# Two state-space layers on one core: scan operands cut into two halves on separate row groups of TensorE, tokens in raster order, and the second layer's dt and u stored part by part

## The chip, the cores and the metric

The kernel runs on one core of a Trainium2 chip. The metric is the device time of one execution in microseconds (us), lower is better. TensorE is called PE, VectorE DVE, ScalarE ACT, GpSimd POOL and SyncE SP; SP issues every DMA of this kernel, in the order of its program.

## The reference

Eight images of 96 channels and 48 x 48 pixels go through two layers. Each projects to 192 channels, applies a 3 x 3 depthwise convolution and SiLU, and forms for every token (pixel) a step width dt (192 values), a vector B and a vector C (16 values each). Then comes a recurrence over tokens for 192 channels x 16 states:

```
def step(h, inp):
    xt, dt, Bt, Ct = inp
    A_bar = jnp.exp(dt[:, :, None] * A)
    h = A_bar * h + dt[:, :, None] * Bt[:, None, :] * xt[:, :, None]
    y = jnp.einsum('bdn,bn->bd', h, Ct)
    return (h, y)
```

The first layer runs it four times, along rows and along columns (sequences of 48 tokens), forward and reversed, then merges, gates and projects back. The second layer runs it once over all 2304 tokens of an image (there A also depends on the channel), then normalizes, gates, projects and adds the result of an instance norm to its input.

## The kernel before, in words

Seven blocks run in series, each with its own SBUF tiles, PSUM tiles and semaphores: a first projection (`p1`), the row scan (`row`), the column scan (`col`), the merge (`merge`), the second projection (`p2`), the long scan (`seq`) and the norm (`norm`). Each engine has its own program in each block. A block walks over 48 tiles of 384 tokens; `pipeline` writes the first two trips out and loops over the rest, and `s.at(lag)` gives the tile that a step handles.

**Projection.** Per token it writes one record of 1296 bf16 values to `rec_dram`: dt, u = dt*x and B, each split into three bf16 parts whose sum is the f32 value (`PARTS` = 3, `REC` = 400 values a part), and six copies of B's parts (`NCOMBO` = 6, 96 values). A tile of 8 image rows by 48 columns lies on the 128 partitions as three patches of 8 rows by 16 columns, so SP stores it in three DMAs of 8x16x1296 (L232).

**Scan.** A tile is 8 sequences of 48 tokens. SBUF partitions 0 to 47 of `rows[par]` take u (six products of parts, 8 sequences each), partitions 48 to 71 take dt (three parts), all 48 tokens along the free axis; `b_diag[par]` takes B on the diagonal blocks, so that a matmul of `b_diag` with `rows` gives dt*B*x for 8 sequences x 16 states on 128 partitions, and `spread` with `rows` gives dt on them. There are two such sets (`par`). SP's step for a tile waits until PE is done with the set (`c_built`, `filled`, L516 and L517) and issues 18 DMAs: six of u (L521), three of dt (L523), eight of B (L525), one of C (`c_raw`, L526). After them it stores y of the tile three before (L532: six DMAs in row and col, three in seq). PE's step for a tile waits for all 18. Per half of the channels (96) it fills PSUM banks `p_fill` alternately with dt (L574, two matmuls of 384 columns) and with dt*B*x (L578, eight of 96 columns), 8 tokens at a time. ACT makes `decay` = exp(A*dt) (L676) and copies `drive` (L681); DVE runs the recurrence (L766: two scans of 4704 elements per half tile in row and col; in seq it also multiplies by A, L723, and scans in thirds, L742); POOL builds `c_diag` from C (L550); PE reduces over states into `p_y` (L591, L606); ACT copies y out.

**Merge and norm** read the y of a tile in three DMAs, one per patch of 8 x 16 tokens (L851, L1077).

Of the kernel before, what the change touches and what calls it, by code (L numbers as in the profile page):

```python
# [29 lines left out]
TOK = HH * WW  # L30
# [18 lines left out]
ROW_DT = NCOMBO * SEQ  # L49
# [64 lines left out]
def project_block(nc, ctx, tag, first_block, x_pad, weights, consts, scratch, to_zero=()):  # L114
# [22 lines left out]
    x_var = sb("x_var", [CM + 1, 2, 3, SUBS, (SEQ + 2) * 16])  # L137
# [27 lines left out]
    sp_step = sem("sp_step")  # L165
    dt_done = sem("dt_done")
# [11 lines left out]
    C_DMAS = 2 if first_block else 1  # L178
    DEPTH = 6
# [5 lines left out]
    def _(sp):  # L185
# [18 lines left out]
        def step(s):  # L204
# [35 lines left out]
        for s in rec_stored:  # L240
            sp.wait_ge(s, 16 * SUBS * (TILES // 3))

    @block.tensor
    def _(pe):
# [7 lines left out]
        def step(s):  # L252
# [23 lines left out]
            if at := s.at(1):  # L276
# [4 lines left out]
                for sub in range(SUBS):  # L281
                    for tap in range(TAPS):
                        dy, dx = divmod(tap, 3)
                        rows = CM + 1 if tap == BIAS_TAP else CM
                        patch = x_var[0:rows, k % 2, dx, sub, dy * 16:dy * 16 + 128]
# [6 lines left out]
    def _(act):  # L292
        def step(s):
            if at := s.at(3):
# [10 lines left out]
                ct = p_sel[0:NS, :, CT]  # L305
                if first_block:
                    act.activation(c_cols[:, k % 3, :].rearrange("p (s c r) -> p s c r", s=SUBS, r=SEQ),
                                   ct.rearrange("p s (r c) -> p s c r", r=SEQ), ACT.Copy)
                act.activation(c_rows[:, k % 3, :].rearrange("p (r s c) -> p s r c", s=SUBS, r=SEQ),
                               ct.rearrange("p s (r c) -> p s r c", r=SEQ), ACT.Copy).then_inc(sel_copied, 1)  # L310
# [7 lines left out]
            if at := s.at(0):  # L318
# [4 lines left out]
                for dx in range(3):  # L323
                    a = act.activation(x_var[0:CM, k % 2, dx].rearrange("c s (r w) -> c s r w", w=16),
                                       xp[:, k % 2, :].rearrange("c (r w) -> c r w", w=PADDED)[:, :, dx:dx + WW].rearrange("c r (s w) -> c s r w", w=16),
                                       ACT.Copy)
# [7 lines left out]
            if at := s.at(4):  # L334
                g, k, b = at
                act.wait_ge(u_done, g + 1)
                if since(g, 3):
                    act.wait_ge(rec_stored[k % 3], 16 * SUBS * (2 * b + k // 3))
# [18 lines left out]
    def _(dve):  # L357
        dve.memset(w_sel[:], 0.0).then_inc(ones_set, 1)
        dve.memset(x_var[CM:].rearrange("c a b s e -> c (a b s e)"), 1.0).then_inc(ones_set, 1)
# [53 lines left out]
def scan_block(nc, ctx, tag, kind, a_log, consts, scratch, y_out, first_dir, operands):  # L413
# [20 lines left out]
    rows, b_diag, c_diag = operands["rows"], operands["b_diag"], operands["c_diag"]  # L434
# [32 lines left out]
    LOADS = NCOMBO + PARTS + SEQ + 1  # L467
# [3 lines left out]
    def tokens(b, k):  # L471

        rec = scratch["rec"]
        if kind == "row":
            return rec.rearrange("(b k s t) e -> b k s t e", b=IMAGES, k=CHUNKS, s=SEQ)[b, k]
        if kind == "col":
            return rec.rearrange("(b t k s) e -> b k s t e", b=IMAGES, k=CHUNKS, s=SEQ)[b, k]
        return rec.rearrange("(s b k t) e -> b k s t e", s=IMAGES, b=8, k=CHUNKS)[b, k]
# [9 lines left out]
    def u_view(b, k, part, lo):  # L488
        return tokens(b, k)[:, :, part * REC + lo:part * REC + lo + DI]

    def b_view(b, k, s):
        return tokens(b, k)[s, :, PARTS * REC:].rearrange("t (q n) -> q t n", q=NCOMBO)
# [12 lines left out]
    def _(sp):  # L505
# [6 lines left out]
        def step(s):  # L512
            if at := s.at(0):
# [44 lines left out]
    def _(pe):  # L558
# [3 lines left out]
        def fill(q, h, par, n):  # L562

            bank = p_fill[n % RING]
            t0 = (n // 2) * GROUP
# [5 lines left out]
            if n % 2 == 0:  # L571
                for half in range(2):
                    ts = slice(t0 + half * GROUP // 2, t0 + (half + 1) * GROUP // 2)
                    mm = pe.matmul(bank[:, half, 0:HD * GROUP // 2].rearrange("p (t c) -> p t c", c=HD), spread[:], rows[par][:, ts, ch], start=True, stop=True)  # L574
# [64 lines left out]
    def _(act):  # L639
# [8 lines left out]
        def place_of(tile, n):  # L648
            t0 = 1 + (n // 2) * GROUP
            return tile[:, :, t0:t0 + GROUP].rearrange("p c (g t) -> p c g t", g=2)  # L650
# [735 lines left out]
```

## Time and profile before

| | |
|---|---|
| time of 3 runs | median 8048.64 us (8044.72 to 8049.98) |
| profiled execution | 8057.45 us, span 8055.6 us, mean granted clock 0.869 |
| stages, us from the span's start | p1 0, row 718, col 2715, merge 4709, p2 5331, seq 6055, norm 7610 |
| busy | PE 6139.5 us (76%), DVE 6158.6 us (76%), ACT 4396.3 us, POOL 3376.9 us |

The profile is of one execution. The shares are means over stages with different limits, so the stage has to be read, not the whole. PE's granted clock is given as a share of 2.4 GHz. DMA issues stand on SP's queue with the time that SP spent on each; a DMA issue counts as no engine's busy time.

### The profile page before, as it was taken

The page shows a single profiled execution, that of the slowest core. Times are in us where ns is not written, and L with a number is a line of the kernel's source. Part 1 is how long each engine was busy: PE and PEld are TensorE (multiplying, and loading weights), DVE is VectorE, ACT ScalarE, POOL GpSimd, SP SyncE. Part 2 cuts the span into 40 slices and gives each one's busy share as a digit, 9 for nine tenths or more (in the row PEclk, how much of TensorE's full clock was granted, in tenths as well). Part 3 has the DMA queues.
Part 4 walks back from the last instruction along what each step waited for, and adds up shares of the span by engine and source line. Part 5 has one row for each costly group of instructions (what it writes and reads, how often), then busy time and mean ns, then how long its engine had stood idle before and what let it go on. Part 6 is the DMA issues. An engine that isn't in the chain of part 4 may idle for free. (4 is left out here: it accounts for less than half of the span.)

```text
span 8055.6 us, 173926 instructions
## 1 busy us (share of the span) xinstructions
PE 6139.5 (76%) x70280; PEld 4240.7 (53%) x70280; DVE 6158.6 (76%) x2272; ACT 4396.3 (55%) x5963; POOL 3376.9 (42%) x1460
## 2 busy tenths in 40 slices
PE   9995777777777577777777779989985666666687
PEld 8884555555555355555555545568872333333343
DVE  2334999999999799999999943323337999999754
ACT  6775555555555455555555511137765666666465
POOL 2112977878778488787787710001110000000001
PEclk9997888888888888888888889999997777777798
DMA  3444444444444344444444445523335555555353
GB/s 87 113 114 79 52 51 54 50 51 52 52 51 53 38 50 53 52 53 52 51 53 52 53 121 167 169 83 113 107 109 56 55 55 55 54 56 54 58 130 98
DMA packets 1184778, 585.50 MB, mean 73 GB/s; under 512 B 948849, under 2 KB 1126337, under 8 KB 1181825
## 3 DMA queue, kind: packets, MB, share of 16 engines
q1 hardware_dynamic: 1184128, 575.98, 42.7%
q8 instruction: 513, 8.40, 0.5%
q14 instruction: 137, 1.11, 0.1%
HBM read 363.16 MB, written 212.94 MB: 72 GB/s over the span
## 5 line engine op out<-in xcount | busy, mean ns | idle before, releaser
L766 DVE TENSOR_TENSOR_SCAN row_state<-row_decay,row_drive 128x4704 f32<-128x4704 f32 x192 | 1913.8, 10039 | 67.3 <-ACT row_drive L681 39.4
L766 DVE TENSOR_TENSOR_SCAN col_state<-col_decay,col_drive 128x4704 f32<-128x4704 f32 x192 | 1913.7, 10040 | 65.1 <-ACT col_drive L681 37.0
L550 POOL TENSOR_TENSOR c_diag<-col_c_raw,col_mask 128x96 f32<-128x96 f32 x192 | 1527.5, 7985 | 467.5 <-PE col_p_y L591 352.1
L550 POOL TENSOR_TENSOR c_diag<-row_c_raw,row_mask 128x96 f32<-128x96 f32 x192 | 1523.2, 7962 | 437.7 <-PE row_p_y L591 364.4
L591 PE MATMUL row_p_y<-row_state,c_diag 128*32 128x96 f32 x18432 | 920.6, 353 | 463.3 <-DVE row_state L766 261.1
L591 PE MATMUL col_p_y<-col_state,c_diag 128*32 128x96 f32 x18432 | 922.4, 353 | 455.1 <-DVE col_state L766 279.9
L676 ACT ACTIVATE row_decay<-row_p_fill,row_neg_a 128x768 f32<-128x768 f32 x576 | 558.4, 969 | 916.2 <-PE row_p_fill L574 654.1
L676 ACT ACTIVATE col_decay<-col_p_fill,col_neg_a 128x768 f32<-128x768 f32 x576 | 558.7, 970 | 914.4 <-PE col_p_fill L574 659.0
L742 DVE TENSOR_TENSOR_SCAN seq_inputs<-seq_decay,seq_inputs 128x1568 f32<-128x1568 f32 x288 | 983.7, 3416 | 3.2
L591 PEld LDWEIGHTS row_p_y<-row_state,c_diag 128*32 128x32 f32 x18432 | 638.5, 131 | 588.0 <-DVE row_state L766 270.0
L591 PEld LDWEIGHTS col_p_y<-col_state,c_diag 128*32 128x32 f32 x18432 | 637.7, 131 | 582.2 <-DVE col_state L766 289.0
L286 PE MATMUL p_p_conv<-p_w_conv,p_x_var 96*128 96x192 f32 (+1 forms) x5184 | 864.6, 327 | 20.3 <-DVE p_w_conv L366 20.3
L286 PEld LDWEIGHTS p_p_conv<-p_w_conv,p_x_var 96*128 96x128 f32 (+1 forms) x5184 | 846.3, 191 | 20.8 <-issue 17.6
L681 ACT ACTIVATE seq_inputs<-seq_p_fill 128x768 f32<-128x768 f32 x576 | 498.9, 866 | 376.1 <-PE seq_p_fill L578 292.7
L578 PE MATMUL seq_p_fill<-rows,b_diag 128*128 128x96 bf16 x4608 | 363.1, 234 | 442.1 <-DVE seq_decay L723 440.4
L550 POOL TENSOR_TENSOR c_diag<-seq_c_raw,seq_mask 128x96 f32<-128x96 f32 x192 | 82.8, 459 | 1436.1 <-PE seq_p_y L606 1364.4
L405 POOL TENSOR_TENSOR p_rec<-p_rec,p_zero 128x48 bf16<-128x48 bf16 (+2 forms) x864 | 177.2, 241 | 1199.8 <-DVE p_rec L387 1199.8
L578 PEld LDWEIGHTS seq_p_fill<-rows,b_diag 128*128 128x128 bf16 x4608 | 290.9, 113 | 658.0 <-DVE seq_decay L723 622.6
L684 ACT ACTIVATE seq_decay<-seq_decay 128x768 f32<-128x768 f32 x576 | 526.4, 914 | 172.8 <-DVE seq_decay L723 161.0
L723 DVE TENSOR_TENSOR seq_decay<-seq_p_fill,seq_neg_a 128x768 f32<-128x768 f32 x576 | 520.9, 944 | 46.9 <-PE seq_p_fill L574 33.2
L681 ACT ACTIVATE row_drive<-row_p_fill 128x768 f32<-128x768 f32 x576 | 497.3, 863 | 0.0
L681 ACT ACTIVATE col_drive<-col_p_fill 128x768 f32<-128x768 f32 x576 | 497.2, 863 | 0.0
(126 smaller groups left out, 8074.3 us busy)
## 6 DMA issues: line engine op xcount, KB each, us to landing
rows<-rec_dram SPq DMA_DIRECT2D x1296, 144.0 KB
rec_dram<-p_rec SPq DMA_DIRECT2D x288, 324.0 KB
merge_y_in<-y_dram SPq DMA_DIRECT2D x144, 384.0 KB
xact_dram<-p_x_cm SPq DMA_DIRECT2D x96, 288.0 KB, 6.0
y_dram<-row_y_sb SPq DMA_DIRECT2D x288, 96.0 KB, 2.2
y_dram<-col_y_sb SPq DMA_DIRECT2D x288, 96.0 KB, 2.2
b_diag<-rec_dram SPq DMA_DIRECT2D x1152, 9.0 KB
merge_xact<-xact_dram SPq DMA_DIRECT2D x96, 192.0 KB
```

Of the source, the lines that this page charges most:

```text
L286: mm = pe.matmul(p_conv[:, sub, 0:DI], patch, w_conv[0:rows, tap, :], start=(tap == 0), stop=(tap == TAPS - 1))
L405: c = pool.tensor_tensor(rec[:, k % 3, sub, lo:lo + n_q * NS].rearrange("p (q n) -> p q n", n=NS), rec[:, k % 3, sub, p * REC + 2 * DI:(p ...
L550: c = pool.tensor_tensor(c_diag[k][:, j::4, j * SEQ:(j + 1) * SEQ], c_raw[k][:, j::4].unsqueeze(2).broadcast_to([128, STEPS // 4, SEQ]), m ...
L578: mm = pe.matmul(bank[:, half, col * HD:(col + 1) * HD], b_diag[par][:, t0 + t, :], rows[par][:, t0 + t, ch], start=True, stop=True)
L591: mm = pe.matmul(p_y[d][32 * col:32 * col + 32, one * HD:(one + 1) * HD], c_diag[par][:, t, :], state[d][:, :, 1 + t], start=(j == 0), sto ...
L676: act.activation(place_of(decay[h], n), pieces(p_fill[n % RING]), ACT.Exp, scale=neg_a[:, 0:1]).then_inc(decay_out, 1)
L681: act.activation(place_of(to, n), pieces(p_fill[n % RING]), ACT.Copy).then_inc(drive_out, 1)
L684: act.activation(place_of(decay[h], n), place_of(decay[h], n), ACT.Exp).then_inc(decay_done, 1)
L723: dve.tensor_tensor(dst, src, by, ALU.mult).then_inc(decay_out, 1)
L742: v = dve.tensor_tensor_scan(tile, flat(decay[h][:, third * HD // 3:(third + 1) * HD // 3, :]), tile, 0.0, ALU.mult, ALU.add)
L766: dve.tensor_tensor_scan(flat(state[d][:])[:, way], flat(decay[h][:])[:, way], flat(drive[h][:])[:, way], 0.0, ALU.mult, ALU.add).then_inc ...
```

## The change

- **Operands in halves.** The 48 tokens of a tile are cut into two halves of 24, which lie on different partitions: `dt_rows` (one tile for both sets, at partition 32*par + 64*half, three parts of 8), `u_rows[par]` and `b_diag[par]` (at 64*half, 48 rows each). The free axis is half as long. SP's 17 loads of u, dt and B become 34 of half the size, dt first; with C there are 35.
- **Matmuls** keep their number, their columns and their order, but each uses only the rows of its half (24 rows for dt, 48 for u), and in a fill of dt*B*x the two halves alternate. A group of 8 tokens is now 4 of the first half and 4 of the second, and `decay`, `drive` and `inputs` are written in two runs of 4.
- **Raster order.** A tile's 384 tokens lie on the partitions in the order of the image, three groups of 128, so `rec_dram` is stored by one DMA of 128x3x1296 in p1, and merge and norm read y in one DMA instead of three. The ACT instructions around them lose their strided views. In p1, `c_cols` is now copied from `c_rows` after a wait (`c_step`).
- **Second layer.** p2 stores no `rec_dram` but `b_seq`, and one array for each part of `dt_seq` and of `u_seq`, in seven DMAs. In the seq scan the 24 tokens of a half are then one run of 4608 bf16 values per sequence.
- POOL no longer zeroes `rows` ahead of p1.

```diff
+    def dt_base(par, half):
+        return 32 * par + 64 * half
...
+    def dt_view(b, k, part):
+        if carried:
+            return tokens(scratch["dt_seq"][part], b, k)
+        return tokens(scratch["rec"], b, k)[:, :, part * REC:part * REC + DI]
...
-                for q, n_q, _ in B_COPIES:
-                    for part in range(n_q):
-                        sp.dma_start(rows[par][(q + part) * SEQ:(q + part + 1) * SEQ], u_view(b, k, part, DI)).then_inc(done, 16)
-                for part in range(PARTS):
-                    sp.dma_start(rows[par][ROW_DT + part * SEQ:ROW_DT + (part + 1) * SEQ], u_view(b, k, part, 0)).then_inc(done, 16)
-                for s_ in range(SEQ):
-                    sp.dma_start(b_diag[par][s_:ROW_DT:SEQ, :, s_ * NS:(s_ + 1) * NS], b_view(b, k, s_)).then_inc(done, 16)
+                for half in range(2):
+                    ts = slice(half * HALF, (half + 1) * HALF)
+                    for part in range(PARTS):
+                        at_ = dt_base(par, half) + part * SEQ
+                        sp.dma_start(dt_rows[at_:at_ + SEQ], dt_view(b, k, part)[:, ts]).then_inc(done, 16)
+                    for q, n_q, _ in B_COPIES:
+                        for part in range(n_q):
+                            at_ = U_BASE * half + (q + part) * SEQ
+                            sp.dma_start(u_rows[par][at_:at_ + SEQ], u_view(b, k, part)[:, ts]).then_inc(done, 16)
+                    for s_ in range(SEQ):
+                        at_ = U_BASE * half + s_
+                        sp.dma_start(b_diag[par][at_:at_ + NCOMBO * SEQ - SEQ + 1:SEQ, :, s_ * NS:(s_ + 1) * NS], b_view(b, k, s_, ts)).then_inc(done, 16)
                 sp.dma_start(c_raw[par][:], c_view(b, k)).then_inc(done, 16)
...
                 for d in range(DIRS):
+                    sp.wait_ge(a_ready, 2)
                     sp.wait_ge(y_copied[d], i + 1 if carried else 2 * i + 2)
...
-                for t in range(GROUP):
-                    half, col = divmod(t, GROUP // 2)
-                    mm = pe.matmul(bank[:, half, col * HD:(col + 1) * HD], b_diag[par][:, t0 + t, :],
-                                   rows[par][:, t0 + t, ch], start=True, stop=True)
+                for t in range(GROUP // 2):
+                    for half in range(2):
+                        k_rows = slice(U_BASE * half, U_BASE * half + NCOMBO * SEQ)
+                        mm = pe.matmul(bank[:, half, t * HD:(t + 1) * HD], b_diag[par][k_rows, t0 + t, :],
+                                       u_rows[par][k_rows, t0 + t, ch], start=True, stop=True)
...
-                for sub in range(SUBS):
-                    to = scratch["rec"].rearrange("(b k r c) e -> b k r c e", b=IMAGES, k=CHUNKS, r=SEQ)[b, k, :, sub * 16:sub * 16 + 16]
-                    sp.dma_start(to, rec[:, k % 3, sub, :]).then_inc(rec_stored[k % 3], 16)
...
+                if first_block:
+                    sp.dma_start(chunk(scratch["rec"]), rec[:, k % 3]).then_inc(rec_stored[k % 3], 16)
+                else:
+                    sp.dma_start(chunk(scratch["b_seq"]), rec[:, k % 3, :, PARTS * REC:]).then_inc(rec_stored[k % 3], 16)
+                    for part in range(PARTS):
+                        for name, lo in (("dt_seq", 0), ("u_seq", DI)):
+                            sp.dma_start(chunk(scratch[name][part]), rec[:, k % 3, :, part * REC + lo:part * REC + lo + DI]).then_inc(rec_stored[k % 3], 16)
...
-                for sub in range(SUBS):
-                    sp.dma_start(y_in[:, r, sub, :], y_of[b, k, sub]).then_inc(done, 16)
+                y_of = scratch["y_seq"].rearrange("(b k s p) e -> b k p s e", b=IMAGES, k=CHUNKS, s=SUBS)
+                sp.dma_start(y_in[:, r], y_of[b, k]).then_inc(done, 16)
```

SP's queue in the seq scan, one tile in the written-out part, before: the loads of a tile and then the store of an older y (`seq_y_sb`). Each row is a line, what is written from what, the shape, and how many in a row.

```order
L521 DMA rows<-rec_dram 8x48x192 x6
L523 DMA rows<-rec_dram 8x48x192 x3
L525 DMA b_diag<-rec_dram 6x48x16 x8
L526 DMA seq_c_raw<-c_seq_dram 128x48
L532 DMA y_seq_dram<-seq_y_sb_0 16x8x192 x3
```

The same place in the change:

```order
L547 DMA dt_rows<-dt_seq_dram 8x4608 x3
L551 DMA u_rows<-u_seq_dram 8x4608 x6
L554 DMA b_diag<-b_seq_dram 6x24x16 x8
L547 DMA dt_rows<-dt_seq_dram 8x4608 x3
L551 DMA u_rows<-u_seq_dram 8x4608 x6
L554 DMA b_diag<-b_seq_dram 6x24x16 x8
L555 DMA seq_c_raw<-c_seq_dram 128x48
L562 DMA y_seq_dram<-seq_y_sb_0 16x8x192 x3
```

The first group of loads is now followed by eight B loads before the second group of loads begins; C and the store of y stand behind all of them. In row and col the same order holds, with loads of 8x24x192 from `rec_dram` and six stores of y.

SP's queue in p2, one tile: the load of the input, the stores of the activated convolution, of C and of the records, before.

```order
L214 DMA xact_dram<-p_x_cm 96x2x384
L224 DMA c_seq_dram<-p_c_rows 16x8x48
L232 DMA rec_dram<-p_rec 8x16x1296 x3
L214 DMA xact_dram<-p_x_cm 96x2x384
L224 DMA c_seq_dram<-p_c_rows 16x8x48
L232 DMA rec_dram<-p_rec 8x16x1296 x3
```

In the change:

```order
L215 DMA xact_dram<-p_x_cm 96x2x384
L225 DMA c_seq_dram<-p_c_rows 16x8x48
L238 DMA b_seq_dram<-p_rec 128x3x96
L241 DMA dt_seq_dram<-p_rec 128x3x192
L241 DMA u_seq_dram<-p_rec 128x3x192
L241 DMA dt_seq_dram<-p_rec 128x3x192
L241 DMA u_seq_dram<-p_rec 128x3x192
L241 DMA dt_seq_dram<-p_rec 128x3x192
L241 DMA u_seq_dram<-p_rec 128x3x192
```

Seven stores stand where three stood, and the next tile's input load stands behind them.

## Rows read from the trace of the kernel before

**Rows 1.** Stages: start:end, length, busy time per engine, PE clock, DMA share, GB/s.

```profile
1200.00:2700.00 1500.00, 1095.38 (x18620) 777.58 (x18612) 1478.53 (x149) 796.52 (x1027) 1147.10 (x145) 0.86 0.40 51
4730.00:5320.00 590.00, 585.40 (x2363) 335.03 (x2362) 193.51 (x237) 68.30 (x141) 0.00 (x0) 1.00 0.54 163
5700.00:6030.00 330.00, 319.43 (x1934) 282.38 (x1932) 105.41 (x100) 240.51 (x331) 43.72 (x216) 0.98 0.38 110
6100.00:7580.00 1480.00, 990.96 (x10128) 506.30 (x10128) 1461.39 (x942) 962.14 (x1223) 81.46 (x188) 0.79 0.51 54
7610.00:8055.00 445.00, 341.78 (x1060) 174.39 (x1060) 217.13 (x276) 264.07 (x481) 37.41 (x8) 0.84 0.44 115
```

**Rows 2.** Costliest groups, one of DVE: busy, mean ns | idle before, its releaser.

```profile
L723 DVE TENSOR_TENSOR seq_decay<-seq_p_fill,seq_neg_a 128x768 f32<-128x768 f32 x576 | 520.9, 944 | 46.9 <-PE seq_p_fill L574 33.2
```

**Rows 3.** Waits of SP's queue, seq scan, 6100 to 7580 us: total, times, longest.

```profile
SPq L521 <- PE seq_p_fill L578: 42.5, 21, 4.7
SPq L517 <- PE seq_p_fill L578: 25.3, 9, 6.5
SPq L532 <- ACT seq_y_sb L655: 6.1, 1, 6.1
```

**Rows 4.** Waits of SP's queue, row scan, 800 to 2680 us.

```profile
SPq L521 <- PE row_p_fill L578: 296.2, 36, 15.7
SPq L517 <- PE row_p_fill L578: 91.8, 9, 16.0
SPq L532 <- ACT row_y_sb L660: 42.0, 5, 26.5
```

**Rows 5.** SP's timeline, one tile of the seq loop: start, length, issues.

```profile
6735.05 7.24 SPq L521 DMA_DIRECT2D rows<-rec_dram  x6
6742.48 7.88 SPq L523 DMA_DIRECT2D rows<-rec_dram  x3
6750.54 13.59 SPq L525 DMA_DIRECT2D b_diag<-rec_dram  x8
6764.32 0.37 SPq L526 DMA_DIRECT2D seq_c_raw<-c_seq_dram  x1
6764.88 2.19 SPq L532 DMA_DIRECT2D y_seq_dram<-seq_y_sb  x3
6767.37 4.41 SPq L521 DMA_DIRECT2D rows<-rec_dram  x5
```

**Rows 6.** One line's issues in all scans: ns, shortest/median/longest.

```profile
L521 SPq DMA_DIRECT2D rows<-rec_dram x864: 277/757/3786, 718.6 to 7524.1; - x173
L525 SPq DMA_DIRECT2D b_diag<-rec_dram x1152: 707/752/3770, 734.5 to 7547.0; - x192
```

**Rows 7.** DMA issues: count, KB each, median us from issue to landing.

```profile
rows<-rec_dram SPq DMA_DIRECT2D x1296, 144.0 KB
norm_x_gate<-x_mid_dram SPq DMA_DIRECT2D x8, 937.5 KB, 6.6
```

**Rows 8.** SP's timeline, start of the seq scan.

```profile
6055.22 7.12 SPq L521 DMA_DIRECT2D rows<-rec_dram  x6
6083.03 7.33 SPq L521 DMA_DIRECT2D rows<-rec_dram  x6
```

**Rows 9.** SP's timeline, p2, one tile and the next one's stores.

```profile
5699.49 2.70 SPq L232 DMA_DIRECT2D rec_dram<-p_rec  x3
5705.66 0.40 SPq L224 DMA_DIRECT2D c_seq_dram<-p_c_rows  x1
5711.85 2.75 SPq L232 DMA_DIRECT2D rec_dram<-p_rec  x3
```

**Rows 10.** PE's waits, norm, 7610 to 8055 us.

```profile
PE norm_p_tr L1125 <- DMA norm_y_in<-y_seq_dram: 40.3, 9, 6.2
```

**Rows 11.** PE's timeline, seq scan, one fill of each kind.

```profile
6745.00 0.82 PE L578 MATMUL seq_p_fill<-rows,b_diag 128*128 128x96 bf16 x8 [2.53 <-DVE seq_decay L723]
6745.62 0.84 PE L574 MATMUL seq_p_fill<-rows,seq_spread 128*128 128x384 bf16 x2
```

More of the change, by code:

```diff
@@ L165, in project_block @@
     sp_step = sem("sp_step")
+    c_step = sem("c_step")
     dt_done = sem("dt_done")
@@ L305, in step @@
                 ct = p_sel[0:NS, :, CT]
+                rows = c_rows[:, k % 3, :].rearrange("p (s t) -> p s t", s=SUBS)
+                a = act.activation(rows, ct, ACT.Copy)
                 if first_block:
[L307 to L310, printed above, removed]
+                    a.then_inc(c_step, 1)
+                    act.wait_ge(c_step, g + 1)
+                    a = act.activation(c_cols[:, k % 3, :].rearrange("p (c r) -> p r c", r=SEQ),
+                                       c_rows[:, k % 3, :].rearrange("p (r c) -> p r c", r=SEQ), ACT.Copy)
+                a.then_inc(sel_copied, 1)
             if at := s.at(2):
@@ L572, in fill @@
                 for half in range(2):
-                    ts = slice(t0 + half * GROUP // 2, t0 + (half + 1) * GROUP // 2)
-                    mm = pe.matmul(bank[:, half, 0:HD * GROUP // 2].rearrange("p (t c) -> p t c", c=HD), spread[:], rows[par][:, ts, ch], start=True, stop=True)
-            else:
-                for t in range(GROUP):
-                    half, col = divmod(t, GROUP // 2)
-                    mm = pe.matmul(bank[:, half, col * HD:(col + 1) * HD], b_diag[par][:, t0 + t, :],
-                                   rows[par][:, t0 + t, ch], start=True, stop=True)
+                    k_rows = slice(dt_base(par, half), dt_base(par, half) + PARTS * SEQ)
+                    mm = pe.matmul(bank[:, half, 0:HD * GROUP // 2].rearrange("p (t c) -> p t c", c=HD), spread[k_rows, :],
+                                   dt_rows[k_rows, t0:t0 + GROUP // 2, ch], start=True, stop=True)
+            else:
+                for t in range(GROUP // 2):
[3 more added lines that the diff above has]
+                                       u_rows[par][k_rows, t0 + t, ch], start=True, stop=True)
             mm.then_inc(filled, 1)
@@ L952, in step @@
                     act.wait_ge(gate_ready, 2 * g + h + 1)
-                    act.activation(by_row(gate[:, k % 2, h, :]), p_g[:, 0:CH].rearrange("p (r s c) -> p r s c", r=SEQ, s=SUBS),
-                                   ACT.Silu).then_inc(gate_done, 1)
+                    act.activation(gate[:, k % 2, h, :], p_g[:, 0:CH], ACT.Silu).then_inc(gate_done, 1)
             if at := s.at(3):
@@ L1048, in norm_block @@
     GATES_AT = 4
-    def by_row(tile):
-        return tile.rearrange("p (s r c) -> p r s c", s=SUBS, r=SEQ)
     ctx.callback(clear)
@@ L1237, in step @@
                     act.wait_ge(gate_ready, 2 * CHUNKS * b + n + 1)
-                    act.activation(by_row(gate[:, chunk, h, :]), p_g[h][0:HD, 0:CH].rearrange("p (r s c) -> p r s c", r=SEQ, s=SUBS),
-                                   ACT.Silu).then_inc(gate_done, 1)
+                    act.activation(gate[:, chunk, h, :], p_g[h][0:HD, 0:CH], ACT.Silu).then_inc(gate_done, 1)
                 act.preload_act_table_set("natural_log_exp_and_others")
@@ L1318, in operand @@
     def operand(name, shape, dtype):
-        return [whole.enter_context(nc.sbuf_tensor(f"{name}{i}", shape, dtype)) for i in range(2)]
+        return [whole.enter_context(nc.sbuf_tensor(f"{name}{i}", shape, dtype)) for i in range(1 if name == "dt_rows" else 2)]
     operands = {
-        "rows": operand("rows", [ROWS, STEPS, DI], BF16),
-        "b_diag": operand("b_diag", [ROWS, STEPS, 128], BF16),
+        "dt_rows": operand("dt_rows", [ROWS, STEPS // 2, DI], BF16)[0],
+        "u_rows": operand("u_rows", [ROWS, STEPS // 2, DI], BF16),
+        "b_diag": operand("b_diag", [ROWS, STEPS // 2, 128], BF16),
         "c_diag": operand("c_diag", [128, STEPS, 32], F32),
@@ L1327, in build @@
     with ExitStack() as ctx:
-        project_block(nc, ctx, "p1", True, ins["x"], first, consts, scratch, [t for tiles in operands.values() for t in tiles])
+        project_block(nc, ctx, "p1", True, ins["x"], first, consts, scratch, operands["b_diag"] + operands["c_diag"])
     with ExitStack() as ctx:
```

79 lines of the change are left out of this document (41 added, 38 removed).

## The prediction, written before the change was run

> **What bounds the kernel now.** I read the stages first. In the row scan DVE is busy 1478.53 of 1500 us, in the seq scan 1461.39 of 1480 [rows 1]; col reads like row. PE sets merge (585.40 of 590) and p2 (319.43 of 330). Norm is bound by no single engine. So an edit pays in the scans only if it shortens DVE or a wait of DVE. DVE's multiplication in seq waited 46.9 us in all, 33.2 of them for PE [rows 2], mostly once, for the first tile.
>
> Then I read the waits of SP's queue, to see how far the loads are from being the bound. A tile of seq has 20 DVE instructions (12 multiplications, 6 thirds of a scan, 2 carries), so 942 in 1480 us are 47.1 tiles, one per 31.4 us. SP waited 42.5 + 25.3 + 6.1 = 73.9 us in that time [rows 3], so its own chain takes (1480 - 73.9)/47.1 = 29.85 us a tile: **seq has 1.6 us of cover**. In row SP waited 296.2 + 91.8 + 42.0 = 429.9 us of 1880 [rows 4]. A row tile is four scans, 40.2 us (1500 us hold 149 scans of 10.07), so 46.8 tiles, a chain of 31.0 us and 9.2 us of cover.
>
> Last I read one tile of that chain [rows 5]: 7.24 us for six u issues, 7.88 for three of dt, 13.59 for eight of B, 0.37 for C, 2.19 for three of y, gaps of about 0.19, and the next tile 32.32 us after this one started. An issue can be short: a u issue with nothing ahead takes 277 ns, its longest 3786; a B issue never less than 707, half of them about 752 [rows 6]. So a load's cost on SP is waiting for room behind loads under way, and a B issue's cost is mostly its own: 0.73 + 0.19 = 0.92 us.
>
> **The change, part by part.**
>
> *Loads of u and dt.* A mean tile's loads and B cost 29.85 less C (0.56) less y (2.49), so 26.8 us. Eight B at 0.92 are 7.4, which leaves 19.4 us for nine loads, 2.16 us for 144 KB [rows 7], 68 GB/s. Afterwards 18 loads carry the same bytes, each again to eight partitions. Bounds for a half load: below, the bare issue, 0.277 + 0.19 = 0.47 us; above, the full price of 2.16. The trace has no load of few partitions with long rows. The nearest row with long rows is the gate's input, 937.5 KB to 96 partitions in 6.6 us from issue to landing, 145 GB/s [rows 7], which doesn't tell what eight partitions take. The row nearest in shape is the load itself, and I take its bytes per microsecond: 1.08 us a half load, 19.4 us a tile, as now. The full price is unlikely: the wait is for transfers, and these halve.
>
> The Trainium skill ("SBUF — State Buffer", Door 1: The DMA port swizzle) says that a DMA's rate depends on how many SBUF ports its partitions reach, four neighbouring partitions share one, and one carries about 27 GB/s. Eight partitions would have about 54 GB/s whatever the length of the rows; the trace's 68 GB/s for loads that overlap their neighbours is of that order. By 54 GB/s a half load would be an estimated 1.37 us and a tile 5 us dearer than I reckon.
>
> *Loads of B.* Sixteen issues for eight. Bounds for half of one: half the price, 0.46 us, or the whole, 0.92. The issues don't go by the number of pieces: u has 8 x 48 of them and takes 277 ns, B has 6 x 48 and takes 707. I take the whole. Of the first eight some are hidden: 13.59 us in the tile above against 7.4 of their own, so SP was still waiting for loads. About three fit behind loads under way, as the first u issues pass without waiting; the second eight then add 5 x 0.92 = 4.6 us, all eight would add 7.4. The second group of loads also starts on an empty queue. **I take +5.5 us a tile.** Seq's chain becomes 35.35 us against DVE's 31.4: 3.95 us over. DVE then waits for PE, PE for the loads: 3.95 x 46 tiles (48 less two that are loaded ahead) = **+182 us**. In row and col the chain becomes 36.5 us against 40.2: hidden, with 3.7 us left; without that cover each microsecond would cost 92 us over the two.
>
> *Starts.* In each scan the first tile's loads are in nobody's shadow; the seq scan's second tile is issued 27.81 us after the first [rows 8]. Three starts at 5.5 us: **+16.5 us**, between 0 and 22.
>
> *y in merge and norm.* One DMA for three. An issue of y's other direction takes 2.19/3 = 0.73 us [rows 5], so two fewer save 1.5 us on SP. In norm PE waited for y nine times, 40.3 us [rows 10]: 9 x 1.5 = **-13 us**, between 0 and -40. In merge PE idles 4.6 us of 590 [rows 1]: nothing.
>
> *Stores in p2.* SP works 6.6 us of a tile's 12.4 (5699.49 to 5706.06, next stores at 5711.85), 2.70 of them for three stores [rows 9]. Seven at the same 0.9 us are 6.3: 10.2 us, under PE's work. The cover goes at 1.2 us a store; at a load's 2.16, the far bound, p2 would lose some 300 us. That bound is for eight partitions, these stores read 128, so I take nothing. p1 stores once for three times: nothing, PE sets it.
>
> *PE.* Fills take 0.82 and 0.84 us at the lower clock, and one of them waits 2.53 us for DVE to free a bank [rows 11]. They can become shorter by half or not at all; DVE's waits for PE in seq are 33.2 us with the start's among them [rows 2]. I take nothing. *ACT and DVE*: writes in two runs of four instead of one of eight. No row has both; if it cost DVE 5% of 944 ns [rows 2], 576 times, it would be 27 us, which in seq would hide behind the loads. *Waits* `a_ready`, `c_step`: the first is over long before, the second lies on ACT, which p2 shows busy 240.51 of 330 [rows 1]. *Zeroing*: ahead of work that starts late; nothing.
>
> **Sum.** 182 + 16.5 - 13 = +185.5 us on the profiled 8057.45, 8243. The median of the runs is 8.8 us lower, so on their scale 8234; I forecast **8234 us**.
>
> **Rivals.**
>
> 1. *Long rows are much faster* (same or faster). If what slows the loads is their 384-byte pieces and not the eight partitions, a half load of 9216 contiguous bytes a partition falls towards 0.47 us in seq. The point that decides: seq stays with DVE when 18 loads take 19.4 - 3.95 = 15.4 us, 0.86 us each (86 GB/s). The gate's 145 GB/s speaks for it; against it, that it went to 96 partitions. Then seq's steady part is as before, its start 5 us shorter, row and col start 11 later, norm gains 13: 8057 - 7, on the runs' scale 8042, by the bounds 8010 to 8065. The Trainium skill ("DMA: Bandwidth & Descriptors", Specifications) gives 512 bytes as the smallest transfer at line rate; by that rule this rival would hold, and the trace has no load of eight partitions that tests it.
>
> 2. *A half B issue costs half*, 0.46 us. The first eight then save 5 x 0.46, the second add 5 x 0.46 and 0.9 for the fresh start: +0.9 us a tile, 30.75 of 31.4, hidden. With 3 us at the starts and norm's 13: 8047 - 9 = 8038; with 0.55 us a piece 31.65, 0.25 over, 8057. The change doesn't do harm, and no good in the scans. For it: half the pieces. Against: u's shorter issue with more pieces.
>
> 3. *Halves cost more than half*, by 20% or more. Then seq pays 3.9 us a tile more (+180) and row's and col's cover is gone too: 8400 and up. For it: every load has a start of its own; against: three stand in the queue at a time.
>
> 4. *PE's gain counts*: if shorter fills let DVE start earlier and take away its waits in row, col and seq, some 20 us each at most (1500 - 1478.53, 1480 - 1461.39), with long rows on top: 7990.
>
> **How the numbers follow.** My forecast 0.45 (its own range 8150 to 8330: B's addition between 4.6 and 7.4 us is -45 to +95), rival 1 0.30, rival 2 0.13, rival 3 0.07, rival 4 0.05. A change of 0.2%, 16 us, is about what a measurement of this kernel can tell from none. Rival 1 lies half under 8032; of rival 2 a quarter, the rest within. Faster 0.23: half of rival 1, a quarter of rival 2, all of rival 4. Same 0.22, slower 0.55. The range 8015 to 8320 leaves out rival 3, rival 4, the lowest part of rival 1 and my forecast's top.
>
> **What would show it.** If right: seq lasts some 180 us longer, row and col the same but for their starts; in seq SP's waits for PE are gone, DVE's wait for PE grows from 46.9 to over 200 us, and PE waits for DMA at each tile; dt and u issues in seq average 1.1 us, B issues 0.73. Rival 1: dt and u issues of seq near 0.3 us, SP waiting for PE more than 74 us. Rival 2: B issues under 0.5 us. Rival 3: row's SP waits gone as well. p2 would show 12.4 us a tile unchanged and PE not waiting for SP. I would be wrong if eight partitions aren't what limits a load, or if a B issue's price goes with its size.

## The result, and the profile after

The change made the kernel faster: 7968.82 us median of 4 runs (7964.55 to 7980.7), against 8049.31 (8044.72 to 8053.86) before. The ratio is 0.9902, 95% interval 0.9885 to 0.9920, some 80 us. The forecast was 8234 us, 185 us slower, with a range from 8015: wrong in sign, and outside its range.

Where the time went shows in the lengths of the blocks, each from SP's first DMA issue in it to that in the next, p1 from the span's start (us, from the profiled executions):

| kernel | p1 | row | col | merge | p2 | seq | norm | span |
|---|---|---|---|---|---|---|---|---|
| before | 714.0 | 1997.4 | 1995.0 | 633.0 | 711.0 | 1561.0 | 444.2 | 8055.6 |
| changed | 709.6 | 1966.6 | 1967.7 | 622.9 | 706.4 | 1552.2 | 443.3 | 7968.8 |
| difference | -4.4 | -30.8 | -27.3 | -10.1 | -4.6 | -8.8 | -0.9 | -86.8 |

Two thirds come from row and col, where I had forecast no change but a dearer start. The stages of row and seq after the change answer to [rows 1], columns as there:

```profile
1200.00:2660.00 1460.00, 972.15 (x18440) 635.42 (x18435) 1459.04 (x147) 830.70 (x1015) 1189.12 (x143) 0.83 0.34 51
6000.00:7490.00 1490.00, 836.84 (x10180) 352.04 (x10180) 1468.13 (x949) 1023.07 (x1237) 91.08 (x192) 0.71 0.32 54
```

DVE is busy 1459.04 of 1460 us in row, where it had 21 us of idle time in 1500. PE is less busy (972.15 of 1460) and its granted clock lower (0.83 where it was 0.86), and neither shows in the time, since DVE sets the pace. In seq DVE still sets it as well. The costliest groups of DVE say what went in row and col (columns as in [rows 2]):

```profile
L798 DVE TENSOR_TENSOR_SCAN col_state<-col_decay,col_drive 128x4704 f32<-128x4704 f32 x192 | 1914.1, 10045 | 37.4 <-ACT col_drive L713 34.2
L798 DVE TENSOR_TENSOR_SCAN row_state<-row_decay,row_drive 128x4704 f32<-128x4704 f32 x192 | 1914.3, 10046 | 35.9 <-ACT row_drive L713 34.4
```

The scans take what they took. Their idle time was 67.3 us in row and is 35.9: the start is 5 us shorter (39.4 to 34.4), and the waits for PE's `p_y`, ten of them before, are nearly gone. DVE's waits in row before, and then in the change (total, times, longest):

```profile
DVE row_state L766 <- PE row_p_y L591: 27.8, 10, 5.2
```

```profile
DVE row_state L798 <- PE row_p_y L623: 1.5, 3, 0.6
```

SP's queue in seq, its waits from 6000 to 7490 us (as [rows 3]) and one tile (as [rows 5]):

```profile
SPq L547 <- PE seq_p_fill L610: 182.5, 36, 8.5
SPq L541 <- PE seq_p_fill L610: 71.3, 9, 8.7
SPq L560 <- ACT seq_y_sb L687: 12.0, 1, 12.0
```

```profile
6712.18 1.24 SPq L547 DMA_DIRECT2D dt_rows<-dt_seq_dram  x3
6713.52 2.57 SPq L551 DMA_DIRECT2D u_rows<-u_seq_dram  x6
6716.29 7.42 SPq L554 DMA_DIRECT2D b_diag<-b_seq_dram  x8
6723.90 1.26 SPq L547 DMA_DIRECT2D dt_rows<-dt_seq_dram  x3
6725.26 2.13 SPq L551 DMA_DIRECT2D u_rows<-u_seq_dram  x6
6727.57 8.00 SPq L554 DMA_DIRECT2D b_diag<-b_seq_dram  x8
6735.77 0.37 SPq L555 DMA_DIRECT2D seq_c_raw<-c_seq_dram  x1
6736.45 2.20 SPq L562 DMA_DIRECT2D y_seq_dram<-seq_y_sb  x3
6743.50 1.23 SPq L547 DMA_DIRECT2D dt_rows<-dt_seq_dram  x3
```

SP waits 265.8 us of these 1490 where it waited 73.9 of 1480. The 949 instructions of DVE are 47.45 tiles, so SP's chain is (1490 - 265.8)/47.45 = 25.8 us a tile, against 29.85 before and the 35.35 that I reckoned. In the tile shown nine loads take 4.1 and 3.7 us where I had 9.7. In row, too, a half load has become cheap, though its runs are as short as before (all issues of a line: ns, shortest/median/longest, as [rows 6]):

```profile
L547 SPq DMA_DIRECT2D dt_rows<-rec_dram x576: 277/286/1642, 714.2 to 4543.5; - x192
L551 SPq DMA_DIRECT2D u_rows<-rec_dram x1152: 273/292/2227, 715.4 to 4546.0; - x192
L551 SPq DMA_DIRECT2D u_rows<-u_seq_dram x576: 272/277/1044, 5978.9 to 7448.0; - x192
L554 SPq DMA_DIRECT2D b_diag<-rec_dram x1536: 707/747/2223, 718.6 to 4554.2; - x192
```

A half load costs SP 0.28 to 0.29 us (medians), which is the bare issue. A half B issue costs what a whole one did, 747 against 752 ns [rows 6]: that step held.

### The profile page after: what moved, and what is told of

It reads as the page before. It is cut to its first block and busy times, and to the rows that moved or that the text cites. A ratio compares the mean times of both kernels' runs of the same rounds, so it can differ in the third digit from the quotient of the medians.

```text
span 7968.8 us, 179308 instructions
## 1 busy us (share of the span) xinstructions
PE 5681.6 (71%) x70280; PEld 3731.4 (47%) x70280; DVE 6158.1 (77%) x2272; ACT 4584.0 (58%) x5963; POOL 3476.7 (44%) x1458
## 5 line engine op out<-in xcount | busy, mean ns | idle before, releaser
L798 DVE TENSOR_TENSOR_SCAN row_state<-row_decay,row_drive 128x4704 f32<-128x4704 f32 x192 | 1914.3, 10046 | 35.9 <-ACT row_drive L713 34.4
L580 POOL TENSOR_TENSOR c_diag<-col_c_raw,col_mask 128x96 f32<-128x96 f32 x192 | 1570.2, 8208 | 397.5 <-PE col_p_y L623 295.2
L580 POOL TENSOR_TENSOR c_diag<-row_c_raw,row_mask 128x96 f32<-128x96 f32 x192 | 1591.8, 8321 | 332.3 <-PE row_p_y L623 272.7
L708 ACT ACTIVATE col_decay<-col_p_fill,col_neg_a 128x768 f32<-128x768 f32 x576 | 600.1, 1042 | 827.8 <-PE col_p_fill L604 473.4
L708 ACT ACTIVATE row_decay<-row_p_fill,row_neg_a 128x768 f32<-128x768 f32 x576 | 599.7, 1041 | 828.0 <-PE row_p_fill L604 467.0
L713 ACT ACTIVATE seq_inputs<-seq_p_fill 128x768 f32<-128x768 f32 x576 | 528.0, 917 | 309.6 <-DVE seq_inputs L774 157.1
L716 ACT ACTIVATE seq_decay<-seq_decay 128x768 f32<-128x768 f32 x576 | 556.1, 965 | 179.6 <-DVE seq_decay L755 170.8
L610 PE MATMUL seq_p_fill<-u_rows,b_diag 48*128 48x96 bf16 x4608 | 243.3, 239 | 553.4 <-DVE seq_decay L755 553.3
L755 DVE TENSOR_TENSOR seq_decay<-seq_p_fill,seq_neg_a 128x768 f32<-128x768 f32 x576 | 521.2, 946 | 38.9 <-PE seq_p_fill L604 26.2
L713 ACT ACTIVATE col_drive<-col_p_fill 128x768 f32<-128x768 f32 x576 | 532.5, 925 | 0.0
L713 ACT ACTIVATE row_drive<-row_p_fill 128x768 f32<-128x768 f32 x576 | 532.2, 924 | 0.0
L398 DVE TENSOR_TENSOR p_rec<-p_rest,p_rec 128x1200 bf16<-128x1200 f32 x96 | 135.3, 1410 | 446.6 <-ACT p_rec L361 446.6
```

The source lines that it names most:

```text
L398: dve.tensor_tensor(rec[:, k % 3, :, 2 * REC:3 * REC], rest[:], rec[:, k % 3, :, REC:2 * REC], ALU.subtract).then_inc(lo_done, 1)
L580: c = pool.tensor_tensor(c_diag[k][:, j::4, j * SEQ:(j + 1) * SEQ], c_raw[k][:, j::4].unsqueeze(2).broadcast_to([128, STEPS // 4, SEQ]), m ...
L610: mm = pe.matmul(bank[:, half, t * HD:(t + 1) * HD], b_diag[par][k_rows, t0 + t, :], u_rows[par][k_rows, t0 + t, ch], start=True, stop=True)
L708: act.activation(place_of(decay[h], n), pieces(p_fill[n % RING]), ACT.Exp, scale=neg_a[:, 0:1]).then_inc(decay_out, 1)
L713: act.activation(place_of(to, n), pieces(p_fill[n % RING]), ACT.Copy).then_inc(drive_out, 1)
L716: act.activation(place_of(decay[h], n), place_of(decay[h], n), ACT.Exp).then_inc(decay_done, 1)
```

## The experiments

The theory after the result had two halves. First, loads cost SP only when its queue is full; B issues between them give the transfers time. Second, DVE's waits for `p_y` come from PE standing still at the end of its loop while a dense burst of loads is under way. The rival is that the row groups did it, by shorter fills. Ratios are to the kernel before, run on the same chip, with 95% intervals. Block lengths are those of one profiled execution, which can lie beside the median: in the kernel before it took 8057.45 us, 8 above the median; with halved loads alone it lies 21 below, with all B last and with whole loads between B 17 below. Norm, whose code most of these kernels share, lies between 433.9 and 450.4. So a few us in one block say little, and where the ratio and the blocks differ, both are given.

**Halved loads alone**, the kernel before with SP's loads cut in two:

```diff
+                for half in range(2):
+                    ts = slice(half * HALF, (half + 1) * HALF)
...
+                        sp.dma_start(rows[par][ROW_DT + part * SEQ:ROW_DT + (part + 1) * SEQ, ts], u_view(b, k, part, 0)[:, ts]).then_inc(done, 16)
```

> The kernel before with one edit: SP loads dt, u and B in halves of 24 tokens (dt, u, B of the first half, then of the second, 35 DMAs), into the same whole tiles; matmuls as before on all 128 rows. Theory 'bursts': shorter, interleaved bursts of loads no longer hold up SP nor PE's fetch of instructions at the end of its loop. Then dt and u issues fall to about 0.3 us, the start of each scan is some 5 us shorter, DVE's waits for p_y in row and col fall from 28 us to under 5 each, and the time is about 7985 us. Rival 'shorter fills': those waits went because row groups give PE slack. Then they stay near 28 us here and the time is about 8035 us. The rule of my forecast (each half load costs SP 1.08 us) would give 8230.

Measured: ratio 0.9946 (0.9927 to 0.9965); blocks 714.2, 1971.3, 1970.1, 632.5, 709.5, 1557.2, 445.5, span 8000.3. dt and u issues have medians of 284 and 292 ns. DVE's waits in row:

```profile
DVE row_state L769 <- ACT row_drive L684: 34.3, 1, 34.3
DVE row_state L769 <- PE row_p_y L594: 6.8, 5, 1.9
```

The start is 5 us shorter and most of the waits for `p_y` are gone with the old matmuls in place: row and col lose 51 of the 58 us that the whole change takes from them. The timed ratio is weaker than the profiled execution (44 us against 55): the median is 8022.79 us, further from the expected 7985 than from the rival's 8035, with the kernel before at 8067.81 on this chip. What decides against the rival are DVE's waits, which should have stayed near 28 us; they fell to 6.8, though not under 5. Row groups are not the main cause.

**Raster order alone**, scans as before (the stores of a tile's records, in both projections; merge, norm and ACT's views as in the change):

```diff
-                for sub in range(SUBS):
...
+                sp.dma_start(chunk(scratch["rec"]), rec[:, k % 3]).then_inc(rec_stored[k % 3], 16)
```

> The kernel before with raster token order alone (one store of rec per tile in both projections, one load of y per tile in merge and norm), scans as before. Both theories: merge about 10 us shorter, p1 and p2 about 4 each, scans and norm unchanged: about 8030 us. If raster order is what shortened the scans, row and col lose some 27 us each here as well, and the time is under 7980.

Measured: ratio 0.9969 (0.9959 to 0.9978); p1 709.5, merge 621.0, p2 702.5, norm 440.0, scans within 1.3 us, span 8027.0. DVE still waits 30.2 us for `p_y` in row. So raster order pays in the projections and in merge, and nothing in the scans.

**The changed kernel with all B loads last**:

```diff
                 for half in range(2):
...
+                for half in range(2):
+                    ts = slice(half * HALF, (half + 1) * HALF)
                     for s_ in range(SEQ):
```

> The changed kernel with SP's order altered: all 18 loads of dt and u, then all 16 of B. Theory 'room in pieces': SP waits once the queue holds some 3 x 48 pieces per sequence. In row and col (24 pieces per sequence in a load) the later dt and u issues then wait, about 1 us each, and the start of each is 5 to 8 us longer than in the change; in seq, where a half load is one piece per sequence, no issue waits. Rival 'room in DMAs': seq's issues wait as well, with a mean over 0.7 us. Either way DVE still sets the loop: 7970 to 8000 us.

Measured: ratio 0.9911 (0.9892 to 0.9931), row 1971.3, col 1971.1, seq 1554.6. SP's start of row, and u's issues by source:

```profile
713.01 1.09 SPq L547 DMA_DIRECT2D dt_rows<-rec_dram  x3
714.14 3.38 SPq L551 DMA_DIRECT2D u_rows<-rec_dram  x6
717.56 3.11 SPq L547 DMA_DIRECT2D dt_rows<-rec_dram  x3
720.72 6.62 SPq L551 DMA_DIRECT2D u_rows<-rec_dram  x6
727.38 13.67 SPq L556 DMA_DIRECT2D b_diag<-rec_dram  x16
```

```profile
L551 SPq DMA_DIRECT2D u_rows<-rec_dram x1152: 277/553/2607, 714.1 to 4547.5; - x192
L551 SPq DMA_DIRECT2D u_rows<-u_seq_dram x576: 272/277/1092, 5984.7 to 7448.1; - x192
L556 SPq DMA_DIRECT2D b_diag<-b_seq_dram x768: 707/722/8228, 5989.8 to 7464.4; - x192
```

The first eight loads pass (0.33 to 0.35 us each) and the ninth takes 1.45; the next nine cost 1.04 and 1.10 us each. That is the price of my forecast, 1.08, and it is paid only once the queue is full. DVE's first wait is 39.3 us again. At the same place the kernel before passes four whole loads (0.67 to 0.79 us each) and the fifth takes 2.20: 4 x 384 pieces there, 8 x 192 here, 1536 in both. (A piece is one contiguous run, here the 384 bytes of one token. The count is rough: at the start of seq, where the kernel before issues whole loads in 0.33 to 0.40 us, three pass.) In seq, where a half load carries the same bytes in 8 pieces instead of 192, all 18 pass at about 0.28 us, so neither the number of DMAs nor their bytes sets this room; pieces fit these cases. But something is full in seq as well: 47 of the 768 B issues, about one a tile, take over 2 us, the longest 8.23. What holds them up stays open.

**The changed kernel with the second layer's records in one store and short runs** (u and B likewise, not shown):

```diff
-    REC_DMAS = 1 if first_block else 2 * PARTS + 1
+    REC_DMAS = 1
...
-        if carried:
-            return tokens(scratch["dt_seq"][part], b, k)
```

> The changed kernel with the second layer's records stored whole (one DMA) and read by seq in runs of 384 bytes, as row and col do. Theory 'eight partitions set a load's rate': a half load takes 1.0 to 1.1 us with short runs as with long, SP still has cover, seq as in the change; about 7965 us. Rival 'long runs': seq becomes bound by its loads and lasts 50 us or more longer: over 8010 us.

Measured: ratio 0.9879 (0.9861 to 0.9898); p2 702.3, seq 1556.7, span 7966.3. SP's waits in seq (6000 to 7490 us) are less, DVE's pace is the same (949 instructions in that time in both):

```profile
SPq L537 <- PE seq_p_fill L600: 117.0, 36, 5.0
SPq L531 <- PE seq_p_fill L600: 41.4, 9, 6.7
SPq L550 <- ACT seq_y_sb L677: 10.7, 1, 10.7
```

169.1 us of waits make a chain of 27.8 us a tile, 2.0 more than with long runs, still far under 31.4. The expected 1.0 to 1.1 us a half load isn't what SP pays: with short runs, too, its issues have a median of 0.29 us in seq; how long a transfer takes the profile doesn't give. Seq is 4.5 us longer and p2 4.1 shorter: storing dt and u part by part neither pays nor costs here.

**The kernel before with whole loads between B loads**, 18 DMAs as before, in another order:

```diff
+                for n, (at_, of) in enumerate(loads):
+                    sp.dma_start(rows[par][at_:at_ + SEQ], of).then_inc(done, 16)
+                    if n:
+                        s_ = n - 1
+                        sp.dma_start(b_diag[par][s_:ROW_DT:SEQ, :, s_ * NS:(s_ + 1) * NS], b_view(b, k, s_)).then_inc(done, 16)
```

> The kernel before with SP's 18 loads in another order and nothing else: dt, then dt or u and B by turns (nine whole loads of 48 tokens, one B after each but the first). Theory 'B covers transfers': what freed SP is that B issues stand between loads, not the halving. Then SP's chain falls from 29.9 us a tile of seq to about 1 + 9 x 2.2 + 3 = 24 us, each start is 3 to 5 us shorter, and if dense bursts cause DVE's waits for p_y in row (28 us) these fall under 10; about 7990 us. Rival 'pieces': with whole loads the queue still fills, a B issue then waits as a load did, and little changes: 8035 us or more.

Measured: ratio 0.9957 (0.9946 to 0.9968), row 1977.0, col 1971.7, seq 1558.7, span 7998.6. SP's waits in seq, and DVE's for `p_y` in row:

```profile
SPq L522 <- PE seq_p_fill L578: 214.5, 36, 8.4
SPq L517 <- PE seq_p_fill L578: 56.6, 8, 9.0
```

```profile
DVE row_state L766 <- PE row_p_y L591: 9.5, 5, 2.3
```

The order alone, with no load halved, lifts SP's waits in seq from 73.9 us of 1480 to 271.1 of 1380 (6100 to 7480 us) and shortens row and col by 44 us, where halving took 51; the start of row gained only 2 us. The timed gain is 0.43%, some 35 us, less than the 59 us expected.

**The kernel before with halved loads and B last**, the first kernel's loads in this order:

```diff
+                for half in range(2):
+                    ts = slice(half * HALF, (half + 1) * HALF)
                     for s_ in range(SEQ):
                         sp.dma_start(b_diag[par][s_:ROW_DT:SEQ, ts, s_ * NS:(s_ + 1) * NS], b_view(b, k, s_)[:, ts]).then_inc(done, 16)
```

> The kernel before with halved loads, all 18 of dt and u first, then 16 of B; matmuls as before. With the halved loads alone (row groups off, B between) and the changed kernel with B last (row groups on) it fills a table of two by two. If dense bursts of loads cause DVE's waits for p_y and row groups only mask them, the waits come back: 15 us or more in row. If halving alone takes them away they stay under 8. Starts as before (39 us of DVE idle in row), time 8005 to 8045 us.

Measured: ratio 0.9972 (0.9962 to 0.9982), row 1976.4, col 1977.0, seq 1573.7. DVE waits 8.1 us for `p_y` in row: most of the waits stay away though B comes last, so the grain of the loads matters, not only what lies between. The start is 38 us. Here seq does become longer, by 12.7 us, and DVE waits for PE there 25 times, 46.8 us in all: this is the one kernel in which part of my forecast's step happens. A load costs SP 0.59 us on the mean in seq, with 0.3 us while there is room and 0.75 to 0.9 after.

**The changed kernel with the halves apart** in a fill of dt*B*x:

```diff
-                for t in range(GROUP // 2):
-                    for half in range(2):
+                for half in range(2):
+                    for t in range(GROUP // 2):
```

> The changed kernel with the eight matmuls of a dt*B*x fill in another order: four of the first half, then four of the second, instead of by turns. If two row groups in turn is what made a fill shorter, these fills take about 0.5 us again at the full clock (0.34 in the change), those of dt stay. DVE sets the scans, so the time stays within 0.2% of the change: 7960 to 7985 us. If the shorter fills matter by themselves, DVE's waits for p_y come back and it is 15 us or more slower.

Measured: ratio 0.9898 (0.9880 to 0.9916), the change's own. But the fills did not go back: 0.35 us here and 0.34 in the change where the granted clock is 1.00 or nearly so, 0.50 in the kernel before. Taking turns within a fill is not what shortens it, and what does stays open.

**The kernel before with dt first**, whole loads, B last:

```diff
+                for part in range(PARTS):
+                    sp.dma_start(rows[par][ROW_DT + part * SEQ:ROW_DT + (part + 1) * SEQ], u_view(b, k, part, 0)).then_inc(done, 16)
                 for q, n_q, _ in B_COPIES:
...
-                for part in range(PARTS):
-                    sp.dma_start(rows[par][ROW_DT + part * SEQ:ROW_DT + (part + 1) * SEQ], u_view(b, k, part, 0)).then_inc(done, 16)
```

> The kernel before with one edit: SP loads dt before u, all whole, B last. DVE's waits for p_y in row were 28 us before and 7 to 10 in the three kernels that kept the old matmuls but loaded dt first and in another grain. If the order dt, u alone takes them away, they are under 10 here and the time is about 8020 us, with the starts as before (39 us in row). If the grain does it (halves, or B between), they stay at 25 to 30 us in row and the time is within 0.2% of before.

Measured: ratio 1.0001 (0.9990 to 1.0012); DVE waits 28.4 us for `p_y` in row. The order of dt and u is not the cause.

**The kernel before with loads that start after PE has passed the end of its loop** (row and col only):

```diff
-                    sp.wait_ge(filled, FILLS * (2 * i - 2))
+                    sp.wait_ge(filled, FILLS * (2 * i - 2) + (0 if carried else 3))
```

> The kernel before with one edit: in row and col SP starts the loads of a tile three fills later, so that PE has passed the end of its loop, where it stands still for up to 7 us, before the burst begins. Whole loads, u first, B last as before. If it is the burst at that moment that lengthens PE's standstill (7.0 us at most before, 3 to 4 in the kernels with smaller loads), the longest is under 4.5 us here, DVE's waits for p_y in row fall from 28 to under 10 us and the time is 8000 to 8020 us. If the standstill has another cause it stays at 6 to 7 us, and the time is 8040 to 8060.

This run decides the second half of the theory. In the kernel before, a burst of loads begins just ahead of the end of PE's loop: SP's row, then PE's (idle time in brackets; "issue" is idle time for which the profile shows no event).

```profile
1378.96 8.16 SPq L521 DMA_DIRECT2D rows<-rec_dram  x6
```

```profile
1383.63 0.82 PE L574 MATMUL row_p_fill<-rows,row_spread 128*128 128x384 bf16 x2 [3.32 <-issue]
...
1391.46 1.59 PE L591 MATMUL row_p_y<-row_state,c_diag 128*32 128x96 f32 x31 [6.08 <-issue]
```

The stop of 3.32 us comes where PE's loop jumps back (two tiles a turn, 21 jumps, 21 such stops in row); PE goes on 4.7 us after the burst began. One fill of each kind and one matmul later it stands still for 6.08 us, and DVE then waits 4 us for `p_y`. All such stops ahead of `p_y` in row (total, times, longest), the kernel before and then the one with later loads:

```profile
PE row_p_y L591 <- issue: 185.8, 69, 7.0
```

```profile
PE row_p_y L591 <- issue: 36.6, 22, 2.5
```

```profile
DVE row_state L766 <- PE row_p_y L591: 0.3, 1, 0.3
```

Measured: ratio 0.9931 (0.9914 to 0.9948), row 1968.7, col 1969.1, seq 1557.6. One number in one wait, with loads, matmuls and their order untouched, takes away 55 us: nearly all of what row and col gain in the change. The loads of C and the stores of y, which stand behind the burst on SP's queue, move with it. The stop at the end of a turn stays (21 times, 59 us in all), so it isn't the burst's. The longest standstill ahead of `p_y` in row parts the kernels in groups: 7.0, 7.5 and 7.6 us with whole loads in a burst (before, raster only, dt first), 3.1 to 4.3 with halved loads or B between, 2.5 here.

The burst alone doesn't make a long stop, though. In the row scan before, it begins 3.8 to 4.7 us ahead of PE's going on at all 21 turns, and only five of them, every fourth, are followed by a stop of 5.8 to 7.0 us; in col one is, with 28.0 us of waits of DVE there all the same. What else it takes stays open.

**The change without row groups**: the edits of the first two kernels together (raster order, whole records, halved loads into whole tiles).

> The changed kernel without its row groups: raster order and whole records from one store, loads halved and B between, but into whole tiles with matmuls over 128 rows as before. If row groups pay nothing where DVE sets the pace, this takes what the two parts gave by themselves: 8049 less about 55 and 28, so 7965 to 7985 us. If they are what the change lives on: 8000 us or more.

Measured: ratio 0.9917 (0.9892 to 0.9943), span 7979.7; row 1972.3, col 1971.5, seq 1557.6. Against the kernel with the same records and row groups (0.9879, span 7966.3) the row groups are worth 6.6 us in row, 5.7 in col and nothing in seq. The ratios differ by 0.38%, some 31 us, but they were taken on two chips and their intervals just overlap, and the median, 7992.39 us, lies above the expected 7965 to 7985: that the row groups pay something fits, how much stays open. DVE's waits for `p_y` are 5.4 us in row without them, 0.5 with them.

**A version that beats both.** In each scan ACT issues the second half of the first tile's loads, beside SP's first half:

```diff
+                    if half == 0 or since(i, 1):
+                        load_half(sp, half, b, k, par, done)
...
+        load_half(act, 1, 0, 0, 0, loaded[0])
         act.wait_ge(c_loaded, 16 * (2 + SEQ))
```

> The changed kernel, but in each scan the second half of the first tile's loads is issued by ACT, which has nothing to do then, beside SP's first half. SP's chain for the first tile falls from 23 to 12 us. If SP's issue sets the start, each scan begins 8 to 11 us earlier: about 30 us in all, 7940 us. If the transfers set it (18 of them of 1.0 us), the start gains only 3 to 5 us each: 7955.

Measured: 7943.20 us median (7937.34 to 7952.93), ratio 0.9862 (0.9845 to 0.9878); row 1958.8, col 1959.8, seq 1542.7: 7.8, 7.9 and 9.5 us shorter than in the change.

**The same with the second layer's records stored whole** and read in short runs.

> The changed kernel with the first tile's second half issued by ACT, and the second layer's records stored whole and read by seq in short runs. The two parts alone gave about 25 us and 0 to 4 us on the change: 7935 to 7945 us. If seq's start pays for the short runs, 7950.

Measured: 7948.78 us (7943.94 to 7967.72), ratio 0.9868 (0.9846 to 0.9890). Whole records add nothing to it.

## Why the prediction was wrong, point by point

- **What bounds the scans: right.** DVE sets row, col and seq before and after.
- **The step that failed: "1.08 us a half load, 19.4 us a tile, as now", and with it +182 us in seq.** The sum priced a half load on SP by its bytes and then put the further B issues on top, as if SP paid for transfers and B in turn. In the tile shown the 18 loads take 7.8 us with their gaps instead of 19.4. The sixteen B take 15.8 where the sum had 7.4 + 5.5 = 12.9, so "I take +5.5 us a tile" for B was not too high. The trace had already said that a load's cost was waiting for room [rows 6]; but in the order before, nine whole loads came together, with nothing else to do on SP while the queue was full. In the change a group of nine halves nearly fits (medians of 0.28 to 0.29 us), eight B issues of 7.4 to 8.0 us in all follow, and the next group finds room again. SP's chain is 25.8 us, shorter by 4.0, where I reckoned it longer by 5.5, and DVE's waits did not grow. The lower bound that I had set aside, 0.47 us, was nearer the value (0.41 to 0.46 with its gap). Of the 4.0 us, 2.0 go with the long runs, as the run with short runs shows. The price that I took shows in row with all B last, once the queue is full.
- **"The whole" price of a B issue: right**, 747 ns against 752.
- **Starts, +16.5 us: wrong for the same reason.** DVE's first wait is 5 us shorter in row and 3 in col, and its waits for PE in seq, mostly the start, are 7 us less (26.2 against 33.2).
- **Row and col "hidden": a missed gain.** I read DVE's waits in row as 21 us of 1500 and made them the top of the fourth rival, "20 us each at most", by shorter fills. The size was about right (26 us of waits went in row); most of it went without row groups, by loads that no longer hold PE up for long, so the cause was another. I had not asked what stood ahead of those waits: PE's "issue" rows name it.
- **Norm, -13 us: wrong.** PE still waits 41.4 us for y, against 40.3 [rows 10], and norm lost 0.9 us. Two issues fewer did not shorten it, so it isn't SP's issuing that it waited for; that the transfer itself sets it is likely but was not tested:

```profile
PE norm_p_tr L1146 <- DMA norm_y_in<-y_seq_dram: 41.4, 8, 6.4
```

- **Merge, nothing: wrong.** Merge lost 10.1 us. Its steady part was full, but its start was not in my window: PE's waits for DMA there are 20.8 us where they were 28.9, the first of them 20.1 where it was 24.6.
- **Stores in p2 hidden: right.** The seven issue in 0.37 to 0.48 us each.
- **Rival 1** ended on the right side: its signs are there (issues near 0.3 us in seq, SP waiting for PE more than 74 us), but with short runs the kernel takes no longer, so long rows are not what decided. The Trainium skill ("DMA: Bandwidth & Descriptors", Specifications) has 512 bytes as the smallest transfer at line rate. The trace agrees in direction: with runs of 384 bytes in seq the DMA share is 0.42, with long ones 0.32, at the same 54 GB/s; SP pays 2.0 us a tile for them, which nothing waits for. From the Trainium skill ("SBUF — State Buffer", Door 1: The DMA port swizzle) the prediction estimated 54 GB/s into eight partitions. With the queue full, 72 KB took 6.62/6 = 1.10 us on SP's queue, 67 GB/s; several loads to other partitions were under way then, so this is no measure of one load alone, and the estimate is neither borne out nor refuted.

What stays open: why PE stands still longer during a burst, and why at one turn in four. The profile lists a DMA queue of instructions of its own, and PE's stop comes at the end of its loop; that its instructions come late behind the loads fits, but was only argued. Shown is that moving the burst takes the long stops away, and DVE's waits with them. It is open as well what makes the fills shorter.

## What to carry to other kernels

Price a DMA on the issuing queue by two numbers, its bare issue and what it costs once the queue is full, and look at what is issued between: transfers go on while SP issues what is dear by itself. Then ask of every wait of the bounding engine what the engine that it waits for did just before; a standstill without a releaser at a loop's end can depend on the burst of loads that begins there, and moving that burst by a few microseconds can be worth more than a faster matmul.

## What the runs showed of the hardware

- The room for outstanding loads fits a count of pieces: at the start of row 8 half loads of 192 pieces or 4 whole ones of 384 pass (three at the start of seq), and the following half loads cost 1.0 to 1.1 us each; in seq 18 half loads of 8 pieces and the same bytes all pass.
- A B issue of 144 pieces takes SP as long as one of 288 (medians 747 and 752 ns, shortest 707 in both). The shortest u issue is 0.27 to 0.28 us with 192 as with 384 pieces, but the first whole loads of row, with room on the queue, took 0.67 to 0.79 us: the prediction's "with nothing ahead takes 277 ns" comes nearest in seq, where the first load of a tile took 0.28 to 0.33 us.
- In seq the same 54 GB/s took a DMA share of 0.51 before [rows 1], 0.42 in the change with short runs and 0.32 with long ones.
- PE's granted clock was lower with row groups (0.836 in the profiled execution against 0.869), and the kernel faster: DVE set the pace, so the lower mean clock cost nothing here.
